# A scan and feed-forward kernel: norm by halves of the tokens, unit copies ahead of a decay, gates a tile earlier, low parts on GpSimd

**Profiler page.** One profiled execution on the slowest core, in us unless ns is written; L12 is line 12 of the kernel. 1 busy time (PEld: TensorE's weight loads), 2 busy tenths in 40 slices (PEclk: granted clock), 3 DMA queues, 4 the chain that ended last, 5 costly groups with the idle time before them and its releaser, 6 DMA issues.

```text
span 269.1 us, 3290 instructions; the slowest of 8 cores (264.7 to 269.1 us)
## 1 busy us (share of the span) xinstructions
PE 218.4 (81%) x1081; PEld 114.7 (43%) x1081; DVE 235.5 (88%) x446; ACT 189.1 (70%) x305; POOL 96.4 (36%) x53
## 2 busy tenths in 40 slices
PE   5996996399788888888898869976607999599994
PEld 2441342245333333333343344432306887378771
DVE  0698799999999999999999999988789899988432
ACT  1239899629969586958696789698798999750310
POOL 0201720663567375738573767553310000000000
PEclk9998769669999999999999997999757999899999
DMA  6783483207428937865688299852000000000002
GB/s 126 166 218 85 119 214 107 76 0 166 151 76 214 248 93 225 213 201 141 151 215 215 55 255 216 150 109 78 0 0 0 5 0 2 0 0 2 0 0 78
DMA packets 12976, 29.39 MB, mean 109 GB/s; under 512 B 4352, under 2 KB 4480, under 8 KB 12960
## 3 DMA queue, kind: packets, MB, share of 16 engines
q1 hardware_dynamic: 8016, 21.40, 26.6%
q0 software_dynamic: 2016, 7.60, 15.4%
q10 hardware_dynamic: 2928, 0.19, 0.9%
HBM read 22.60 MB, written 0.56 MB: 86 GB/s over the span
## 4 chain that ended last, share of the span: by engine, by line
DVE 52%; PE 18%; ACT 13%; issue 8%; DMA 6%; SPq 1%; DVEq 0%; POOL 0%; POOLq 0%
DVE plane L592 21%; DVE h L679 15%; PE bank L946 7%; PE bank L961 5%; DVE pair L739 5%; DMA idx_in<-in_idx_gu 4%; ACT idx_s L380 4%; PE bank L837 4%; ACT bank L389 3%; DMA win_sb<-in_win_t 3%; ACT w_gu L368 2%; PE bank L864 1%; ACT wd L372 1%; PE bank L924 1%; DVE delta L646 1%
## 5 line engine op out<-in xcount | busy, mean ns | idle before, releaser
L837 PE MATMUL bank<-plane,table 128*128 128x512 f16 (+1 forms) x432 | 112.0, 399 | 14.9 <-ACT w_gu L368 10.2
L310 POOL TENSOR_TENSOR h<-du,b_rows 128x2048 f32<-128x2048 f32 x15 | 67.8, 4520 | 59.1 <-DVE plane L592 46.3
L592 DVE TENSOR_SCALAR plane<-idx_s 128x1024 f16<-128x1024 int16 (+1 forms) x216 | 74.8, 421 | 4.2 <-ACT idx_s L380 4.2
L837 PEld LDWEIGHTS bank<-plane,table 128*128 128x128 f16 x432 | 42.1, 102 | 78.5 <-DVE plane L592 22.5
L679 DVE TENSOR_TENSOR_SCAN h<-bank,h 128x512 f32<-128x512 f32 x64 | 72.9, 1202 | 0.0
L389 ACT ACTIVATE bank<-delta,neg_a 128x512 f32<-128x512 f32 x64 | 41.7, 688 | 28.4 <-DVE h L679 28.4
L946 PE MATMUL bank<-xt_hi,w_gu 128*128 128x256 f16 (+1 forms) x176 | 39.1, 273 | 0.2 <-ACT xt_lo L527 0.2
L946 PE MATMUL bank<-xt_lo,w_gu 128*128 128x256 f16 (+1 forms) x176 | 39.0, 273 | 0.0
L907 PE MATMUL bank<-consts,h 128*128 128x128 f32 x128 | 22.2, 298 | 13.3 <-DVE h L679 13.0
L380 ACT ACTIVATE idx_s<-idx_in,consts 128x1024 int16<-128x1024 int32 (+1 forms) x27 | 30.8, 1142 | 1.7 <-DMA idx_in<-in_idx_gu 1.6
L496 ACT ACTIVATE pair<-bit,lut_s,lut_d 128x512 f32<-128x512 int16 x42 | 30.2, 806 | 0.0
(11 more groups left out here) (113 smaller groups left out, 201.3 us busy)
## 6 DMA issues: line engine op xcount, KB each, us to landing
idx_in<-in_idx_gu SPq DMA_DIRECT2D x20, 512.0 KB, 4.7
b_rows<-b_scratch SPq DMA_DIRECT2D x8, 512.0 KB, 5.7
acc_d<-y_part POOLq DMA_DIRECT2D x7, 512.0 KB, 8.3
z_t<-y_part POOLq DMA_DIRECT2D x6, 512.0 KB, 7.3
idx_in<-in_idx_dn SPq DMA_DIRECT2D x10, 256.0 KB, 6.2
xg_sb<-in_x_gate SPq DMA_DIRECT2D x1, 1024.0 KB, 8.6
idx_d<-in_idx_dn POOLq DMA_DIRECT2D x1, 768.0 KB, 7.9
idx_in<-in_idx_gu SPq DMA_DIRECT2D x2, 384.0 KB, 5.7
```

The lines of the kernel that those rows point to most:

```text
L310: pool.tensor_tensor(h[:, n % HSLOTS], du[:], b_rows[:, g % 2, n % GRP:n % GRP + 1, :].to_broadcast([P, ET, L]), ALU.mult).then_inc(S["db_ ...
L592: dve.tensor_scalar(plane[:, s % 2, q, 0:w], idx_s[:, s % 2, 0:w], float(q), None, ALU.is_equal).then_inc(S["planes_ready"], 1)
L837: m = pe.matmul(bank[DEC_BANK[k % 3]][:, 0:w], table[:, q, :], plane[:, s % 2, q, c:c + w], start=(q == 0), stop=(q == PLANES - 1))
```

**Timings so far.**

| what | us |
|---|---|
| time, median of 3 runs (270.09 to 270.55) | 270.25 |
| the profiled execution's own time | 271.11 |
| its span (slowest core, core 2; the others 264.7 to 267.8) | 269.1 |
| TensorE busy | 218.4 (81%) |
| VectorE busy | 235.5 (88%) |
| ScalarE busy | 189.1 (70%) |
| GpSimd busy | 96.4 (36%) |

**Reference program.**

```python
# x: (4, 512, 512), ctx: (4, 512, 256); a selective scan with 16 states over 512 channels, gated by norm(x)
x = x + scan_block(ctx, _layernorm(x), ...)      # 16 states: state = state * exp(d_t * A) + d_t * u_t * B_t
                                                 # y = sum over states of state * C_t, + D * u, * silu(z)
def _ghost_linear(x, idx, lut):                  # weights are entries of a table of 16 numbers
    return jnp.einsum('bsh,oh->bso', x, lut[idx])
def ffn(x):                                      # 512 -> 1376 -> 512
    gate = _ghost_linear(x, gate_idx, lut)
    up = _ghost_linear(x, up_idx, lut)
    return _ghost_linear(jax.nn.silu(gate) * up, down_idx, lut)
x = x + ffn(_layernorm(x))
```

**Change tried.** Where a state of the scan has two steps of decoding, ScalarE copies the units of one of them, and casts the index two steps on, ahead of the last decay of the next state instead of behind it. The last output, the gating, the sum, the statistics and the scale of the second norm go tile of tokens by tile of tokens; the power of GpSimd works on one tile at a time and the factor 256 has moved into the variance (2^-16 before the power -1/2). The bits and masks of the tree's first tiles are computed ahead of it. The low part of xn is subtracted by VectorE out of PSUM, not by a product with a negated identity on TensorE and a copy by ScalarE, and the tree's first selection stands ahead of it. Each gate is a tile of the tree earlier. The low parts of h (all but the last) and of the tree's down tiles are subtracted by GpSimd. ScalarE writes the lines of a tile around the high parts of h. The last four down tiles go by tiles of tokens, and the output is scaled, added and stored by halves of the columns, the first tile of tokens stored whole.

```diff
-        GATES = ((), (0,), (1, 2), (3, 4), (5, 6), (7, 8), (9,), (10,))
-        assert TREE == 6 and [j for g in GATES for j in g] == list(range(JT))
+        GATES = ((0,), (1, 2), (3, 4), (5,), (6, 7), (8, 9), (10,))
+        assert len(GATES) == TREE + 1 and [j for g in GATES for j in g] == list(range(JT))
+
+        def early(n):
+            return max(0, SCAN_STEPS[n + 1] - SCAN_STEPS[n] - 1)
...
-            for tt in range(TT):
-                sp.wait_ge(S["out_ready"], tt + 1)
-                sp.dma_start(out[tt * P:(tt + 1) * P, :], out_sb[:, tt, :]).then_inc(S["out_stored"], 16)
-            sp.wait_ge(S["out_stored"], TT * 16)
+            sp.wait_ge(S["out_ready"], 2)
+            sp.dma_start(out[0:P, :], out_sb[:, 0, :]).then_inc(S["out_stored"], 16)
+            for c in range(2):
+                cols = slice(c * (HID // 2), (c + 1) * (HID // 2))
+                sp.wait_ge(S["out_ready"], 3 + c)
+                sp.dma_start(out[P:TO, cols], out_sb[:, 1, cols]).then_inc(S["out_stored"], 16)
+            sp.wait_ge(S["out_stored"], 3 * 16)
...
-            pool.wait_ge(S["fin_stat"], 4)
-            pool.tensor_tensor(nsc[:, 2, :], nsc[:, 0, :], half[:, 0:TT], ALU.pow).then_inc(S["npow"], 1)
-            pool.wait_ge(S["npow"], 1)
-            pool.tensor_scalar(nsc[:, 3, :], nsc[:, 2, :], 256.0, 1.0, ALU.mult, ALU.mult).then_inc(S["npow"], 1)
+            for tt in range(TT):
+                pool.wait_ge(S["fin_stat"], 6 * tt + 6)
+                pool.tensor_tensor(nsc[:, 2, tt:tt + 1], nsc[:, 0, tt:tt + 1], half[:, tt:tt + 1], ALU.pow)\
+                    .then_inc(S["npow"], 1)
+
+            def low_down(j):
+                pool.wait_ge(S["wdhi_ready"], j + 1)
+                pool.tensor_tensor(wd_lo[:, JD + j, :], pair[:, j % 2, 0, :], wd_hi[:, JD + j, :], ALU.subtract)\
+                    .then_inc(S["wdlo_ready"], 1)
+
+            def low_h(j):
+                r = rows(j)
+                pool.wait_ge(S["hhi_ready"], j + 1)
+                pool.tensor_tensor(h_lo[0:r, j, :], q_gate[0:r, j % RING, :], h_hi[0:r, j, :], ALU.subtract)\
+                    .then_inc(S["hlo_ready"], 1)
+
+            for j in range(TREE):
+                low_down(j)
+                for i in GATES[j]:
+                    low_h(i)
...
                 if n:
-                    for s in range(SCAN_STEPS[n - 1], SCAN_STEPS[n]):
+                    for s in range(SCAN_STEPS[n - 1] + early(n - 1), SCAN_STEPS[n]):
                         copy_units(s)
                         if s + 2 < NS:
                             cast(s + 2)
@@ -481,20 +501,20 @@
                     for r in range((n + 1) * ET, (n + 1) * ET + DEC_RING):
                         decay(r)
                     weigh(n)
-
-            def lines(j):
-                act.wait_ge(S["bit0_ready"], j + 1)
-                if j < 2:
-                    act.wait_ge(S["ht_ready"], (DS - 2 + 2 * j) * TT)
-                for k in ACT_LINES:
-                    if j >= 2 and k == 6:
-                        act.wait_ge(S["picked"], 2 * (j - 1))
-                    if j >= 2 and k == 4:
-                        act.wait_ge(S["level"], j - 1)
-                    if j >= 2 and k == 0:
-                        act.wait_ge(S["wdlo_ready"], j - 1)
-                    act.activation(pair[:, j % 2, k, :], bit0[:, j % 2, :], ACT.Identity, scale=lut_d[:, k:k + 1],
-                                   bias=lut_all[:, 2 * k:2 * k + 1]).then_inc(S["pairs_act"], 1)
+                    for s in range(SCAN_STEPS[n], SCAN_STEPS[n] + early(n)):
+                        copy_units(s)
+                        if s + 2 < NS:
+                            cast(s + 2)
...
-            lines(0)
-            lines(1)
+            act.wait_ge(S["bit0_ready"], 1)
+            act.wait_ge(S["ht_ready"], (DS - 2) * TT)
+            for k in ACT_LINES:
+                line(0, k)
+            act.wait_ge(S["bit0_ready"], 2)
+            act.wait_ge(S["ht_ready"], DS * TT)
+            for k in ACT_LINES[:3]:
+                line(1, k)
             for g in range(KG // 2):
                 act.wait_ge(S["xnt_ready"], g + 1)
                 act.copy(xt_hi[:, 2 * g:2 * g + 2, :], bank[3 + g][:].rearrange("p (a t) -> p a t", t=TO))\
                     .then_inc(S["xhi_ready"], 1)
-            for g in range(KG // 2):
-                act.wait_ge(S["xsub_ready"], g + 1)
-                act.copy(xt_lo[:, 2 * g:2 * g + 2, :], bank[3 + g][:].rearrange("p (a t) -> p a t", t=TO))\
-                    .then_inc(S["xlo_ready"], 1)
+            for k in ACT_LINES[3:]:
+                line(1, k)
             for j in range(TREE):
                 for i in GATES[j]:
                     gate(i)
                 high_down(j)
-                if j:
-                    for i in GATES[j - 1]:
-                        high_h(i)
                 if j + 2 < TREE:
-                    lines(j + 2)
-            for j in range(TREE, TREE + 2):
+                    act.wait_ge(S["bit0_ready"], j + 3)
+                    for k in ACT_LINES[:2]:
+                        line(j + 2, k)
                 for i in GATES[j]:
-                    gate(i)
-                for i in GATES[j - 1]:
                     high_h(i)
-            high_h(JT - 1)
+                if j + 2 < TREE:
+                    for k in ACT_LINES[2:]:
+                        line(j + 2, k)
+            for i in GATES[TREE]:
+                gate(i)
+                high_h(i)
...
             lowest_bit(0)
             line_seven(0)
-            last_output(DS - 1)
             lowest_bit(1)
-            line_seven(1)
-
-            dve.wait_ge(S["accd_done"], TT)
-            dve.wait_ge(S["gzt_ready"], TT)
+            for i in range(3):
+                mask(0, i)
+
+            dve.wait_ge(S["merged"], 2)
+            dve.wait_ge(S["ct_ready"], 1)
             dve.wait_ge(S["gz_copied"], TT)
-            for tt in range(TT):
-                dve.tensor_tensor(x1[:, tt], acc_d[:, tt], gz[:, tt], ALU.mult).then_inc(S["x1_ready"], 1)
             dve.wait_ge(S["x_loaded"], 16)
             for tt in range(TT):
-                dve.wait_ge(S["x1_ready"], TT + tt)
-                dve.tensor_tensor(x1[:, tt], x1[:, tt], out_sb[:, tt], ALU.add).then_inc(S["x1_ready"], 1)
-                if tt == 0:
-                    for i in range(3):
-                        mask(0, i)
-                dve.wait_ge(S["x1_ready"], TT + tt + 1)
-                m = dve.bn_stats(stats2[:, tt, :], x1[:, tt, :])
-            m.then_inc(S["fin_stat"], 1)
-            dve.wait_ge(S["fin_stat"], 1)
-            for tt in range(TT):
-                m = dve.bn_aggr(mv2[:, tt, :], stats2[:, tt, :])
-            m.then_inc(S["fin_stat"], 1)
-            dve.wait_ge(S["fin_stat"], 2)
-            dve.tensor_scalar(nsc[:, 0, :], mv2[:, :, 1], EPS, None, ALU.add).then_inc(S["fin_stat"], 1)
-            dve.tensor_scalar(nsc[:, 1, :], mv2[:, :, 0], -1.0, None, ALU.mult).then_inc(S["fin_stat"], 1)
-
-
-            dve.wait_ge(S["npow"], 2)
+                step = 6 * tt
+                dve.wait_ge(S["ht_ready"], (DS - 1) * TT + tt + 1)
+                dve.scalar_tensor_tensor(acc_d[:, tt, :], bank[TURN_BANK[tt]][:], ct[:, tt, DS - 1:DS],
+                                         acc_d[:, tt, :], ALU.mult, ALU.add).then_inc(S["accd_done"], 1)
+                dve.wait_ge(S["accd_done"], tt + 1)
+                dve.tensor_tensor(x1[:, tt], acc_d[:, tt], gz[:, tt], ALU.mult).then_inc(S["fin_stat"], 1)
+                dve.wait_ge(S["fin_stat"], step + 1)
+                dve.tensor_tensor(x1[:, tt], x1[:, tt], out_sb[:, tt], ALU.add).then_inc(S["fin_stat"], 1)
+                dve.wait_ge(S["fin_stat"], step + 2)
+                dve.bn_stats(stats2[:, tt, :], x1[:, tt, :]).then_inc(S["fin_stat"], 1)
+                dve.wait_ge(S["fin_stat"], step + 3)
+                dve.bn_aggr(mv2[:, tt, :], stats2[:, tt, :]).then_inc(S["fin_stat"], 1)
+                dve.wait_ge(S["fin_stat"], step + 4)
+                dve.tensor_scalar(nsc[:, 0, tt:tt + 1], mv2[:, tt, 1:2], EPS, 2.0 ** -16, ALU.add, ALU.mult)\
+                    .then_inc(S["fin_stat"], 1)
+                dve.tensor_scalar(nsc[:, 1, tt:tt + 1], mv2[:, tt, 0:1], -1.0, None, ALU.mult)\
+                    .then_inc(S["fin_stat"], 1)
+
             dve.wait_ge(S["unit_ready"], unit_no(NS))
             for tt in range(TT):
+                dve.wait_ge(S["npow"], tt + 1)
                 dve.tensor_scalar(xn[:, tt], x1[:, tt].rearrange("p (g w) -> p g w", w=HALF).unsqueeze(2)
-                                  .broadcast_to([P, KG, 2, HALF]), nsc[:, 1, tt:tt + 1], nsc[:, 3, tt:tt + 1],
+                                  .broadcast_to([P, KG, 2, HALF]), nsc[:, 1, tt:tt + 1], nsc[:, 2, tt:tt + 1],
                                   ALU.add, ALU.mult).then_inc(S["xn_ready"], 1)
-            select(0)
-            mask(1, 2)
-            low_down(0)
-            for j in range(1, TREE):
```

(154 more changed lines are left out.)

**After the run.** Run time went down by 3.3%.

The changed kernel takes 261.81 us (median of 4 runs, 260.29 to 262.51) against 270.18 us for the kernel before, 8.4 us less; the ratio is estimated at 0.967, interval 0.963 to 0.971.

A forecast was written before the change was run, and what follows sets the result against it. Three engines take turns in setting the end: VectorE is full in the scan, then one chain runs to TensorE's gate-up and down products. Savings of 1.5 + 1.8 + 3.3 + 0.2, about 6.8 us, gave 263.4 us, range 260.5 to 266.2.

The forecast's parts named there:

- scan: End of the scan: the last output starts some 1.5 us earlier, with copies of one step put ahead of the decay.
- norm: Last output to first gate-up product, 14.6 us: 1.8 us off, net of a first selection of about 2.5 us.
- feed-forward: TensorE's gate-up and down stage: 4.8 us gained, 1.5 us given back, so 3.3 us off.
- end: Output at the kernel's end, done by halves: worth some 0.2 us.
- the last decode waits 2.57 us for copies behind a decay: Scan end: ACT's copies of low weights stood behind a decay waiting for a scan; moving them brings some 1.5 us.
- the first half's xn and turn hide behind the second half's power: Norm by halves: the first half's xn and turn run during the second half's power; part of the 1.8 us.
- both the wait and the slow products behind it go: TensorE: 3.4 us wait for low parts of h and six products' 2.74 against 1.29 us both go, 4.8 us.
- a slow first tile of gate-up: First gate-up tile may run at a lower clock, without subtraction products keeping TensorE busy ahead: 1.5 us given back.
- the way to the other side: GpSimd's low parts and VectorE's selections slow each other; gates late for seven gate-up tiles, 1.2 us each; 272 us.
- the output by halves: Output at the kernel's end, by halves: worth some 0.2 us.

**Why the prediction was right, and where its steps were not.**

The main cause of the 8.4 us: VectorE's selections for the tree (the six down tiles that it selects) no longer hold up TensorE in the feed-forward part. Before, TensorE waited 3.4 us on the slowest core for low parts of h (h minus its high f16 part), which stood on VectorE behind selections of later tiles, and then ran six products in 2.74 us that later took 1.29. With the gates a tile later and the low parts on VectorE, and all else as changed, the kernel took 268.0 us, where the kernel before took 270.6 us beside it: about 6 of the 8.4 us are lost without these two parts. With only one of the two taken back it stayed at 261.4 us (gates later) and 260.4 us (low parts on VectorE), against 261.8 us as changed: either one is enough, and together they bring no more than one. The second cause is the scan: with the unit copies and index casts back behind the decay the kernel took 264.6 us, 2.8 more than as changed.

The norm's gain depends on the main cause. With both parts taken back the stretch from the last output to gate-up was still 2.1 us shorter than before, but feed-forward took 60.9 us on the slowest core, 3.5 us more than before: TensorE began sooner and waited longer, because the wait ends with VectorE's queue, 41 us behind the last output in either kernel. The gains of the scan (the last output itself comes sooner) and of the end were kept there.

Point by point:

- That the time falls to 263.4 us, within 260.5 to 266.2: right, and partly by luck. Four terms were to bring 1.5 (scan), 1.8 (norm), 3.3 (feed-forward) and 0.2 us (end). On the slowest core they brought 2.7, 2.1, 3.1 and 1.0, but the scan's gain came from another step than the one priced, and one of the norm's steps cost time instead of saving it.
- That the last decode waits 2.57 us for copies behind a decay, so that moving them brings 1.5 us: the mechanism failed, though a gain was there. With the units moved at the last such state only, the scan's stretch stayed at 146.3 to 146.7 us, where the changed kernel has 144.3 to 144.9 and the kernel with no unit moved 146.3 to 147.1. The gain comes from index casts that the same move brings forward at an earlier state: VectorE no longer waits 1.7 us in two places for them. The failed step was to price the copies and pass over the casts that move with them. Whether moving the earlier states without the last one would bring all of it was not tried.
- That the first half's xn and turn hide behind the second half's power: the first xn does, and the halves cost more than that. With the norm taken whole the kernel took 259.8 us, and the stretch from the last output to gate-up was 11.8 us against 12.6. Each step by halves waits for the one before it (0.72 us from start to start instead of 0.60), which makes the steps ahead of the power 1.2 us longer; the hidden xn gives 0.5 us back. The turn gives nothing: it took 3.65 us on TensorE either way, and with the first tile's turned whole the first bank for ScalarE came no sooner (10.0 us behind the last output, 9.2 with the norm whole). Nor does gate-up wait for the turn, which had ended 1.36 us before: it waits for the low part of xn, ahead of which the first selection (2.49 us) and a line stand on VectorE. The norm's 2.1 us come in spite of the halves: bits, masks and a line left the stretch (from the last output to the last step ahead of the power 7.3 us before, 5.5 with the norm whole), one GpSimd step went, and the time from xn to gate-up, with the single subtraction, fell from 4.7 to 3.9 us. The Trainium skill (VectorE: DVE Perf Modes, section The DRAIN you can't avoid) reports the same time for eight copies with a semaphore after each as with one after the last. That comparison does not settle this one: here every step sets a semaphore in both kernels, and what differs is whether a step waits for the one right in front of it, which starts it 0.12 us later.
- That both the wait and the slow products behind it go, 4.8 us, and that 1.5 us are given back by a slow first tile of gate-up: the first half is right, feed-forward fell from 57.5 us on the slowest core to 53.3 on five cores. The second is right in kind and rarer than assumed: three cores took 54.3 to 54.8 us. On two of them the granted clock was still 0.50 (the 1.2 GHz level) when gate-up began, on the third it fell to 0.50 a microsecond later, and the three lost 1.1 to 1.5 us against the others, where the clock was 1.00 from the first gate-up product on. That the missing subtraction products are the reason was not tested. Windows in the first tile of gate-up, core 4 (one of the three) and core 7 (us, busy time of PE, PEld, DVE, ACT, POOL, then the granted clock):

```profile
203.00:204.00 1.00, 1.00 (x7) 0.69 (x5) 1.00 (x3) 1.00 (x2) 0.00 (x0) 0.50 0.03 8
201.00:202.00 1.00, 1.00 (x8) 0.56 (x8) 1.00 (x3) 1.00 (x3) 0.00 (x0) 1.00 0.03 8
```

- That GpSimd and VectorE could slow each other, the way to the other side: they do, and it did not reach the path. The largest selections took 2.81 us instead of 2.47, but the change leaves TensorE enough room that it never waited for their results.
- That the output by halves brings 0.2 us: the end is 1.0 us shorter on the slowest core, and not by the halves alone. Before, both tiles of tokens were scaled at the end, in 1.41 us; now the last down tiles go by tiles of tokens, the first tile is scaled 2.6 us ahead of the second, and 0.88 us are left at the end. The last store has half the bytes (1.8 us to landing against 2.3).

**What to carry to other kernels.**

When an engine waits for a small result that another engine has queued behind large work, see first whether its place in that queue can be changed; here moving the gates within the queue did as much as giving the small work to a third engine. Undo such parts alone and together: each looked worthless alone, and the pair carried about 6 of 8.4 us. Before cutting a chain of dependent steps into halves, look whether what follows hangs on the first half; here gate-up hung on VectorE's own queue, and the halves cost 0.75 us.

**What the runs showed of the hardware that was not expected.**

How long GpSimd takes for a subtraction of 128x256 beside VectorE's selections was not known. The instructions that write the low parts of h, on GpSimd and VectorE (count: minimum, median and maximum ns):

```profile
L361 POOL TENSOR_TENSOR h_lo<-q_gate,h_hi x10: 667/1568/2839, 210.9 to 248.8; 128x256 f16<-128x256 f32 x10
L775 DVE TENSOR_TENSOR h_lo<-q_gate,h_hi x1: 421/421/421, 252.6 to 252.6; 96x256 f16<-96x256 f32 x1
```

The same work took 0.67 to 2.84 us on GpSimd and 0.42 on VectorE (with the low parts on VectorE those of 128x256 took 0.42 us in the mean). VectorE's selections of 128x2048 grew by 14% (2.81 against 2.47 us) and those of 128x1024 as much (1.50 against 1.31), while those of 128x512 stayed at 0.73 us. GpSimd's spans are rough, so the selections are the surer sign. The Trainium skill (GPSIMD Engine Reference, section 1, Specifications) says that GpSimd shares its interfaces to SBUF with VectorE and names contention with VectorE instructions in a two-port mode or with two SBUF inputs. The trace agrees in that the larger predicated copies, which read two tiles, slowed down.
